# Where a graph network kernel makes its attention score weights and clears its buffers

**Trace summary.** One profiled execution on the slowest core, in us unless ns is written; L12 is line 12 of the kernel. 1 busy time (PEld: TensorE's weight loads), 2 busy tenths in 40 slices (PEclk: granted clock), 3 DMA queues, 4 the chain that ended last, 5 costly groups with the idle time before them and its releaser, 6 DMA issues.

```text
span 1193.5 us, 16453 instructions
## 1 busy us (share of the span) xinstructions
PE 989.8 (83%) x5215; PEld 690.4 (58%) x5215; DVE 660.6 (55%) x1792; ACT 390.5 (33%) x596; POOL 23.1 (2%) x40
## 2 busy tenths in 40 slices
PE   2489799799696989899987688988686399999587
PEld 2478555455234767667756536765355377777465
DVE  6878799898656777650213873135862631112460
ACT  0000388577552433411200332116742221112011
POOL 5000000000000000000000000000000000000100
PEclk9999899899898999999998798997887699999779
DMA  8000000000000000011100000120000002121001
GB/s 257 22 1 1 1 0 1 1 1 1 2 1 1 1 1 1 2 35 53 53 1 1 0 1 18 63 62 1 1 1 0 1 21 61 61 63 60 17 17 40
DMA packets 13761, 27.54 MB, mean 23 GB/s; under 512 B 1540, under 2 KB 3808, under 8 KB 13320
## 3 DMA queue, kind: packets, MB, share of 16 engines
q1 hardware_dynamic: 13704, 26.78, 7.5%
HBM read 26.13 MB, written 0.64 MB: 22 GB/s over the span
## 4 chain that ended last, share of the span: by engine, by line
PE 70%; DVE 19%; ACT 5%; issue 3%; DMA 1%; DVEq 0%; SPq 0%; ACTq 0%
PE PS L1050 13%; PE PS L1081 13%; PE PS L967 6%; PE PS L794 5%; PE PS L856 4%; PE PS L771 3%; PE PS L1143 2%; PE PS L748 2%; PE PS L742 2%; PE PS L1259 2%; PE PS L956 2%; PE PS L905 2%; DVE big L1575 2%; PE PS L837 1%; PE PS L893 1%
## 5 line engine op out<-in xcount | busy, mean ns | idle before, releaser
L1050 PE MATMUL PS<-XT,wtile 128*128 128x500 f32 (+1 forms) x576 | 172.0, 443 | 0.8 <-ACT gateT_ids L719 0.8
L1081 PE MATMUL PS<-wtile,hid_all 128*125 128x256 f32 x720 | 169.2, 383 | 0.0
L1050 PEld LDWEIGHTS PS<-XT,wtile 128*128 128x128 f32 x576 | 100.8, 197 | 75.3 <-issue 70.6
L1081 PEld LDWEIGHTS PS<-wtile,hid_all 128*125 128x125 f32 x720 | 131.0, 190 | 19.4 <-issue 0.7
L558 ACT ACTIVATE hid_all<-PS,cols 128x625 f32<-128x625 f32 x72 | 56.3, 783 | 262.4 <-PE PS L1050 195.8
L1771 DVE TENSOR_TENSOR hid_all<-hid_all,big 128x625 f32<-128x625 f32 x48 | 38.8, 811 | 160.1 <-ACT hid_all L558 160.1
L967 PE MATMUL PS<-big 125*125 125x257 f32 x384 | 107.5, 391 | 0.0
L794 PE MATMUL PS<-hid_all 128*125 128x176 bf16 (+11 forms) x520 | 78.2, 297 | 8.1 <-DVE hid_all L1494 8.1
L794 PEld LDWEIGHTS PS<-hid_all 128*125 128x125 bf16 x520 | 65.6, 143 | 16.8 <-DVE hid_all L1494 9.2
L1597 DVE TENSOR_SCALAR big<-big,node_id 125x500 bf16<-125x500 f16 x248 | 67.9, 346 | 7.4 <-PE PS L856 6.5
L1457 DVE TENSOR_SCALAR hid_all<-node_iota,id 125x125 bf16<-125x125 f16 (+2 forms) x280 | 65.5, 311 | 8.9 <-PE PS L774 7.2
(11 more groups left out here) (392 smaller groups left out, 1513.1 us busy)
## 6 DMA issues: line engine op xcount, KB each, us to landing
wtile<-in_wffn SPq DMA_DIRECT2D x72, 256.0 KB, 2.6
rows<-in_rows SPq DMA_DIRECT2D x1, 1728.5 KB, 15.9
wmat<-in_wmat SPq DMA_DIRECT2D x1, 1483.0 KB, 14.2
rows<-in_rows SPq DMA_DIRECT2D x1, 1300.0 KB, 16.2
X<-in_x SPq DMA_DIRECT2D x1, 625.0 KB
out_x<-X SPq DMA_DIRECT2D x1, 625.0 KB
wout<-in_wout SPq DMA_DIRECT2D x1, 512.0 KB, 17.2
big<-in_idxrow SPq DMA_DIRECT2D x2, 156.2 KB
```

The lines of the kernel that those rows point to most:

```text
L1050: ins = mm(wide(2 * (u % 2))[:, c0:c1, :], wtile[:, u, h * 128:h * 128 + 128], XT[:, h, c0 * P:c1 * P], start=(h == 0), stop=(h == 1 and n ...
L1081: ins = mm(yv(j), src[:, u % 2, j * P:j * P + P], wtile[:, u, 256:512], start=False, stop=last, skip_group_check=True)
```

**Old kernel.**

- profiled execution, its own time: 1195.26 us
- its span: 1193.5 us, 16453 instructions
- PE busy: 989.8 us (83%)
- PEld busy: 690.4 us (58%)
- DVE busy: 660.6 us (55%)
- ACT busy: 390.5 us (33%)
- POOL busy: 23.1 us (2%)
- chain that ended last: PE 70%, DVE 19%, ACT 5%, issue 3%, DMA 1%
- mean granted TensorE clock: 0.918
- GpSimd's clearings of tab16, hs16 (two) and w2by: 1.16, 4.48, 0.84, 0.98 us

**Computes.**

```python
x = x + gnn0(x)            # messages of 20000 edges summed by node
x = x + ffn0(x)            # 32 experts, one per node
...                        # gnn1, ffn1
# graph layer 2, each head, and then once more for the output layer
h = x @ W.T + b
s_src = h @ a[:d]
s_dst = h @ a[d:]
e = exp(-leaky_relu(s_src[src] + s_dst[dst], 0.2))
...                        # ffn2, gnn3, ffn3
```

**Patch.** The clearings of `tab16`, `w2by` and `hs16` move from GpSimd to the head of VectorE's program, ahead of its wait for x, and the two that GpSimd counted no longer count (17 constants become 15; VectorE's wait for the ninth goes). The ten calls of `score_weights` leave the message loop and stand in the first feed-forward, ahead of `centre`; their scratch lies in `big` and no longer in `XT`.

```diff
-        NCONST = 17
+        NCONST = 15
@@ gpsimd
             g.memset(ones_row[:], 1.0).then_inc(c, 1)
-            g.memset(tab16[:], 0.0).then_inc(c, 1)
...
             g.memset(s5b[:], 0.0).then_inc(c, 1)
-            link(g.memset(hs16, 0.0))
-            g.memset(hs16[:, :, 24:27], 1.0).then_inc(S["hs16_set"], 1)
-            g.memset(w2by[:], 0.0).then_inc(c, 1)
@@ vector, before its first input
+            v.memset(tab16[:], 0.0)
+            v.memset(w2by[:], 0.0)
+            link(v.memset(hs16, 0.0))
+            v.memset(hs16[:, :, 24:27], 1.0).then_inc(S["hs16_set"], 1)
             dve.wait_ge(S["x_in"], 16)
             normalize(0)
...
             link(v.tensor_copy(TAB[:], PS[0:P, 4, 0:80].rearrange("p (j c) -> p j c", c=16)[:, :, 0:14]))
-            dve.wait_ge(S["consts"], 9)
@@ vector, messages
-            scratch = XT[:, :, :].rearrange("p h n -> p (h n)")[:, 0:1024]
+            scratch = big[:, 0, 0:1024]
...
                     messages(per * m, lambda q: usual_node_tiles(8 * per * m + q))
-                    score_weights(2 * m)
                     with dve.Fori(per * m + 1, per * m + per - 1) as i:
                         messages(i, lambda q: [m])
                     end = per * m + per - 1
                     messages(end, lambda q: usual_node_tiles(8 * end + q))
-                    score_weights(2 * m + 1)
...
             with dve.Else():
-                for n in range(10):
-                    score_weights(n)
                 messages(0, lambda q: range(J))
@@ vector, first feed-forward
+            for n in range(10):
+                score_weights(n)
             centre(wm("W_heads", 0))
```

**Effect.** The edit saved 0.68% of the run time.

| kernel | runs | median us | lowest to highest us |
|---|---|---|---|
| before | 11 | 1191.71 | 1188.59 to 1197.29 |
| after | 11 | 1183.85 | 1181.08 to 1186.40 |

The ratio is 0.9932, with a 95% interval of [0.9915, 0.9949]: about 8 us faster, 6 to 10 by the interval. The new median lies 1.9 us above the predicted 1182 and inside the range. The forecast was 13 us off 1195.25; against the eleven runs' median before, 7.9 came off. That is a gain within 1%, to which the prediction gave 0.41, and not one of over 1%, to which it gave 0.56.

What follows compares the result with a forecast made beforehand. The prediction took TensorE to bound the message loop and VectorE's chain the start. Waits 8, clock 1 and start 4 summed to 13 us off 1195.25, with the moved work at cost 0: 1182 us, range 1175 to 1190.

Steps and rivals of the forecast that it cites:

- What bounds the kernel at the message loop: Message loop: TensorE sets the pace; of its 9.2 us of waits on VectorE 1.3 stay, so 8 us come off.
- a clock that no longer falls: Message loop: 1 us more comes off because the granted clock, 0.82 in the worst stretch, no longer falls.
- What the moved work costs: First feed-forward: some 15 us of score weights fit in VectorE's 46.5 us idle wait for TensorE, cost 0.
- The start: Start, where VectorE's chain is the path: without GpSimd's clearings up to 4.7 us come off, counted as 4.
- GpSimd's id casts: Start: they move up beside VectorE's instructions and may hold them in the clearings' place, so 4 us is counted.
- The clearings on VectorE: Start: some 7.5 us of clearings run on VectorE before its first input at 9.34 us, where it was idle, cost 0.
- The forecast way to slower: Start: VectorE's clearing runs several times longer than 4.48 us, early chain some 20 us late, 1202 us; slower by over 1% 0.03.
- The base: Whole kernel: the forecast subtracts 13 us from 1195.25 us, a time before that scattered by 9 us.

**Why the prediction was right about the place of the gain and wrong about the start.**

What bounds the kernel at the message loop. The prediction read that TensorE sets the pace there and that VectorE's score weights and node finishing stop it: 9.2 us of waits, of which 1.3 would stay. That held: 1.6 us stayed, about half of it at the node finishing and half at the loop's first messages. It added 1 us for a clock that no longer falls, so 9 in all; in the traces the loop went from 121.8 to 112.1 us, 9.7 less. The clock's part is 1 to 3 us, and not in every execution: three profiles of kernels that keep the score weights in the loop have a stretch of lower clock near its middle and took 121.7 to 123.7 us, two have none and took 120.6 and 120.7. From the loop's first transpose to the first feed-forward's sum all five took 216.2 to 217.1 us, and the three with the score weights moved 206.4 to 206.8, so about 10 us. **This is the main cause of the measured 8 us.** With the score weights alone moved and the clearings left on GpSimd, the loop took 112.0 us and the whole ratio was 0.9932 [0.9901, 0.9963], the ratio of the full change (0.9932 [0.9915, 0.9949]).

What the moved work costs. The prediction had 0 for the 15 us of score weights in the first feed-forward, in front of VectorE's 46.5 us wait. The wait shrank to 31.0 us, and from the last transpose ahead of the feed-forward to its sum it took 85.6 us both times (499.9 to 585.5 and 488.2 to 573.8). Held.

The start. The prediction took 4 us for VectorE's tensor_scalar no longer held by GpSimd's clearing (3.97 and 1.38 us, for 0.33; the 3.64 and 1.05 saved make its 4.7, less what the id casts might take). This step failed, not in its mechanism but in how often it applies. The mechanism is shown: with the same clearings on GpSimd but 15 us earlier both instructions took 0.29 us, and with the two engines made to start together one took 4.33. The kernel with that meeting forced took 1196.90 us, the one with the clearings 15 us earlier 1190.55; by their ratios to the kernel before, each in its own group of runs, they lie 7.5 us apart. The size was read from one execution. GpSimd's first constant came at 12.75 us in that trace, at 13.68 in a second of the same kernel and at 14.12 with only the score weights moved. In the last the clearing began behind VectorE's tensor_scalar, and the start was as early as in the kernel after (first one-hot product 43.1 us in both). So the move of the clearings gains 4 to 5 us at the start where they meet, as in both profiles of before (first one-hot product at 48.2 and 47.3 us), and next to nothing where they don't. Alone it measured 0.9996 [0.9982, 1.0010], at most 2 us by the interval, and 2.3 by the medians; the highest run went from 1202.46 us (of 31) to 1195.39 (of 12). How often they meet was not counted. An estimate: at a granted clock of 0.915 the straight lines through the runs give 1194.2 and 1193.0 us for before in its two groups, 1197.1 with the meeting forced and 1191.0 with the clearings early, as if a third to a half of the executions met. The prediction warned that GpSimd's id casts would take the clearings' place: true for 0.7 us (0.99 against 0.29), and another 0.2 went to the other tensor_scalar (0.49), which ran beside small GpSimd clearings. The lowest run with the clearings alone moved is 1.0 us above the lowest of before beside it (1190.11 against 1189.09): where nothing meets, the move may even cost about as much, but that is not shown.

The clearings on VectorE. Counted as 0, and 0 by the trace: done 2.58 us before x arrives. The forecast way to slower, a clearing several times longer on VectorE, did not come; the large one takes 2.19 us there against GpSimd's 4.48. The Trainium skill, in "VectorE: DVE Perf Modes", section "Zero memsets can be issued as uint32 (trn2)", says that a VectorE clearing of zeros over 2-byte elements can go at 4 bytes per element; the trace agrees, with 125x2560 uint32 where GpSimd had 125x5120 bf16. The clearing of `w2by` stayed 128x1028 bf16 on VectorE and took 0.92 us.

The holding itself. What the traces show is that VectorE's tensor_scalar ends about when GpSimd's clearing does (19.10 + 4.33 = 23.43 against 18.92 + 4.37 = 23.29), while MAX8 beside a clearing keeps its 0.43 us. The Trainium skill, in "SBUF — State Buffer", section "Who interferes with whom", says that VectorE's cast and tensor_scalar can enter a mode that needs the pair of ports shared with GpSimd, and that whichever engine issues first keeps the pair for its whole instruction while the other waits. The trace agrees with its 4.33 us, and with a cast that took 1.35 us beside a clearing of 1.16 and 0.43 without one; that these instructions are in such a mode is not shown by any run here.

The base. The forecast started from 1195.25 us, the middle of three runs that ranged over 8.7. Eleven runs gave 1191.71. The forecast of 1182 was thus helped by a base 3.5 us too high against a gain 5 us too large: 13 forecast, 7.9 measured. That the two errors offset each other is luck.

What stays open. About 10 us for the score weights and 0 to 2 for the clearings would make 10 to 12, and 8.1 ± 2 was measured. The one profile of the kernel after took 3 us longer between 78 and 369 us, where half clock lasted longer, and 2.6 longer behind 585 us; it was made at 0.909, the lowest clock among its eleven runs. The earlier start is not the cause: three other kernels that start as early, at 41.8 to 43.2 us, took 290.6 to 291.0 us from the last one-hot product to the loop's first transpose, as before (290.7; after 293.7), and 599.6 to 600.0 from the first feed-forward's sum to the last add (before 600.3; after 602.9). With 5 us put back in front of the kernel after, runs at one clock were 4.2 us or more longer. What remains is a lower clock of some executions, whose cause no run here isolates. The longest runs of before (1202 us) are not explained by the meeting alone either, as the longest with the meeting forced took 1199.45.

**What to carry to other kernels.**

Small work that a helping engine does between the steps of a loop cost the bounding engine here whatever exceeded the loop's lead. Look for the next long wait of the helper and put the work there; the sum of the bounding engine's waits, less what a remaining stop still takes, gave 7.6 us here of the 10 or so that were gained; part of the rest is the clock that fell at a stop. Before a long instruction in one trace is counted as a saving, ask whether the two engines that meet are tied to each other or to separate arrivals: if separate, a microsecond's shift removes the meeting, and several profiles, or the scatter of the runs at one clock, tell what it is worth. A profile made at another clock than its fellow can show losses that the change did not cause. When base and change differ by less than the base's own scatter, more runs of the base are worth more than a finer sum.

**What the runs showed of the hardware that was not expected.**

GpSimd's first affine_select starts 11.37 to 12.94 us after the memset before it, in profiles where nothing holds it that the trace shows. With 7 us of clearings put in front of it, it still came 9.5 us behind the last of them, at 18.40 us, and the start of this kernel was still the earliest of all (first one-hot product at 41.8 us). MAX8 and MATCH_REPLACE8 run at 0.43 and 0.41 us beside a GpSimd clearing that holds a tensor_scalar of the same shape for 4 us. And a tensor_scalar recorded as starting at 19.31 us was held for the length of a clearing recorded as starting at 19.47: the order of two recorded starts 0.2 us apart does not tell which of the two is held.
